# Whole-group instead of within-group sharing of an elementwise product between VectorE and GpSimd in an FP32 interaction kernel

**Trace summary.** How to read it: one execution, slowest core, us unless ns; L and a number is a source line. 1 busy time by engine, 2 the same in 40 slices (tenths; PEclk the granted TensorE clock), 3 DMA queues, 4 the chain that set the end, 5 groups by cost and what they waited for, 6 DMA issues and landing times.

```text
span 992.9 us, 13680 instructions
## 1 busy us (share of the span) xinstructions
PE 961.5 (97%) x4448; PEld 397.3 (40%) x4448; DVE 792.7 (80%) x912; ACT 286.9 (29%) x681; POOL 795.2 (80%) x236
## 2 busy tenths in 40 slices
PE   5778999999999999999999999999999999999997
PEld 4123444444444444444444443444444344444432
DVE  4355888888888888888889888888988888898884
ACT  2221333232232323223232322323332232333211
POOL 2338889888888888888888888888888888888884
PEclk9998999999999999999999999999999999999999
DMA  7433544554554455455445445544554554454340
GB/s 194 141 134 124 207 169 167 219 194 166 193 203 170 168 219 193 159 202 201 167 173 219 190 161 202 200 166 175 219 189 159 205 198 161 182 219 184 147 197 1
DMA packets 27105, 177.14 MB, mean 178 GB/s; under 512 B 3981, under 2 KB 4855, under 8 KB 19148
## 3 DMA queue, kind: packets, MB, share of 16 engines
q1 hardware_dynamic: 27092, 176.97, 48.7%
HBM read 171.45 MB, written 5.51 MB: 178 GB/s over the span
## 4 chain that ended last, share of the span: by engine, by line
PE 92%; issue 4%; POOL 2%; POOLq 1%; ACT 0%; DMA 0%; DVE 0%; SPq 0%
PE ps L342 67%; PE ps L324 10%; PE ps L350 5%; PE ps L311 5%; PE ps L329 4%; POOL prod L702 1%; PE ps L366 1%; POOLq L75 1%; POOL hsplit L688 0%; DMA x0t_sb<-x0t_dram 0%; ACT hpool L470 0%; POOL x0split L205 0%; SPq L271 0%; POOL gbsplit L708 0%; ACT x0split L463 0%
## 5 line engine op out<-in xcount | busy, mean ns | idle before, releaser
L342 PE MATMUL ps<-prod,c 117*64 117x512 f32 (+1 forms) x3072 | 699.2, 603 | 11.1 <-POOL prod L702 11.1
L702 POOL TENSOR_TENSOR prod<-hpool,x0rep 117x1536 f32<-117x1536 f32 (+1 forms) x96 | 381.2, 3989 | 114.8 <-ACT hpool L470 114.8
L702 POOL TENSOR_TENSOR prod<-hpool,h2rep 126x1536 f32<-126x1536 f32 (+2 forms) x96 | 366.5, 3834 | 39.9 <-ACT hpool L470 39.9
L342 PEld LDWEIGHTS ps<-prod,c 117*64 117x64 f32 (+1 forms) x3072 | 216.8, 138 | 395.3 <-issue 374.5
L578 DVE TENSOR_TENSOR prod<-ps,x0rep 117x2048 f32<-117x2048 f32 x96 | 219.3, 2285 | 37.9 <-PE ps L324 36.7
L578 DVE TENSOR_TENSOR prod<-ps,h2rep 117x2048 f32<-117x2048 f32 (+1 forms) x96 | 219.3, 2284 | 26.5 <-PE ps L324 26.5
L470 ACT COPY hpool<-ps 117x512 f32<-117x512 f32 x192 | 106.4, 588 | 455.1 <-PE ps L324 454.4
L324 PE MATMUL ps<-hsplit,sel 104*117 104x512 f32 (+1 forms) x384 | 120.2, 422 | 0.0
L559 DVE TENSOR_TENSOR hsplit<-ps,hsplit 39x256 fp32r<-39x256 f32 x256 | 108.0, 422 | 11.5 <-ACT h3sum L458 5.8
L596 DVE TENSOR_TENSOR prodx<-ps,h2rep 120x512 f32<-120x512 f32 x64 | 41.3, 686 | 81.4 <-PE ps L329 81.4
L455 ACT CAST hsplit<-ps 39x256 fp32r<-39x256 f32 x256 | 93.8, 366 | 10.2 <-PE ps L311 5.2
(11 more groups left out here) (43 smaller groups left out, 235.0 us busy)
## 6 DMA issues: line engine op xcount, KB each, us to landing
h2rep<-h_scratch SPq DMA_DIRECT2D x32, 2016.0 KB
x0rep<-x0h_dram SPq DMA_DIRECT2D x32, 1872.0 KB
h2rep<-h_scratch SPq DMA_DIRECT2D x32, 480.0 KB
x0rep<-x0e_dram SPq DMA_DIRECT2D x32, 468.0 KB
x0t_sb<-x0t_dram SPq DMA_DIRECT2D x64, 156.0 KB, 9.1
h_scratch<-h2full SPq DMA_DIRECT2D x64, 78.0 KB
cw_vt<-cw_dram SPq DMA_DIRECT2D x1, 624.0 KB, 6.3
cw_sb<-cw_dram SPq DMA_DIRECT2D x1, 624.0 KB, 18.7
```

Of the source, the lines that this page charges most:

```text
L342: last = nc.tensor.matmul(acc[side * O:(side + 1) * O, :], weights[0:k, j * TILES + i, :], prod[0:k, t % BUFS, side, i, :], start=(j == 0 ...
L702: nc.gpsimd.tensor_tensor(out=prod[0:k, t % BUFS, 1, own, :], in0=hpool[0:k, t % VGROUPS, :].unsqueeze(1).to_broadcast([k, tiles, N]), in1 ...
```

**Starting point.**

| | before |
|---|---|
| median of three runs | 993.57 us (993.31 to 993.88) |
| the profiled execution, own time | 994.67 us |
| its span | 992.9 us |
| granted TensorE clock, mean | 0.994 |
| TensorE busy | 961.5 us, 97% |
| VectorE busy | 792.7 us, 80% |
| GpSimd busy | 795.2 us, 80% |
| ScalarE busy | 286.9 us, 29% |

**Computes.**

```python
X = X0                                            # (512, 39, 64)
for gw, gb, cw, cb in layers:
    H = einsum('bhd,de->bhe', X0, gw) + gb
    Xn = einsum('bhd,bmd,ohm->bod', H, X, cw) + cb[None, :, None]
    pools.append(Xn.sum(axis=-1))
    X = Xn
y = concatenate(pools, axis=-1) @ fcW.T + fcb     # (512, 1)
```

**Patch.** GpSimd now multiplies all four tiles of the second side of units 0, 1, 2, 4 and 5, and nothing of unit 3. VectorE multiplies both sides of unit 3 from PSUM, and the first side alone of the other units. TensorE waits for GpSimd before the first matmul of a unit, where it waited before the first tile that GpSimd had made. The staging tile `hpool` is indexed by a table, unit 3 needs no copy, and GpSimd's small subtraction `rest_x0` follows unit 2 instead of unit 3.

```diff
@@ -32,7 +32,9 @@
 ONE = F + 1
 
 UNITS = 2 * VGROUPS
-POOL_TILES = (3, 3, 4)
+
+POOL_UNITS = (0, 1, 2, 4, 5)
+HPOOL = {0: 0, 1: 1, 2: 2, 4: 0, 5: 1}
 BUFS = 3
 QUARTERS = 4
 QB = SIDE_B // QUARTERS
@@ -209,6 +211,10 @@
 
             return step.n * UNITS + t + 1
 
+        def pool_to(step, t):
+
+            return step.n * len(POOL_UNITS) + sum(u <= t for u in POOL_UNITS)
+
         def krows(t):
             layer, j = unit(t)
             return KROWS[layer][j]
@@ -247,12 +253,12 @@
 
             def after_unit(step, t):
                 sp.wait_ge(multiplied, units_to(step, t))
-                sp.wait_ge(pool_multiplied, units_to(step, t))
+                sp.wait_ge(pool_multiplied, pool_to(step, t))
 
             def run(step):
                 n = step.n
                 if not isinstance(n, int):
-                    for value in (n + 1, (n + 2) * QUARTERS, (n + 2) * 32, (n + 1) * 16, n * UNITS + 3, n * UNITS + 6, n * 2 + 1, n * 2 + 2):
+                    for value in (n + 1, (n + 2) * QUARTERS, (n + 2) * 32, (n + 1) * 16, n * UNITS + 3, n * UNITS + 6, pool_to(step, 2), pool_to(step, 5), n * 2 + 1, n * 2 + 2):
                         sp.compute_val(value)
                 if step.has_next2:
                     sp.wait_ge(x0_rest, n + 1)
@@ -335,9 +341,9 @@
                 if j == 0:
                     wait(pe, evicted, step.n * EVICTS + layer)
                 pe.wait_ge(multiplied, units_to(step, t))
+                if t in POOL_UNITS:
+                    pe.wait_ge(pool_multiplied, pool_to(step, t))
                 for i in range(TILES):
-                    if i == TILES - POOL_TILES[j]:
-                        pe.wait_ge(pool_multiplied, units_to(step, t))
                     for side in range(2):
                         last = nc.tensor.matmul(acc[side * O:(side + 1) * O, :], weights[0:k, j * TILES + i, :], prod[0:k, t % BUFS, side, i, :],
                                                 start=(j == 0 and i == 0), stop=False)
@@ -465,9 +471,14 @@
             def copy_for_pool(step, t):
                 act.wait_ge(spread, units_to(step, t) * 2)
 
-                wait(act, pool_multiplied, units_to(step, t) - VGROUPS)
+                before = [u for u in POOL_UNITS if HPOOL[u] == HPOOL[t] and u < t]
+                if before:
+                    act.wait_ge(pool_multiplied, pool_to(step, before[-1]))
+                elif not step.first:
+                    last = max(u for u in POOL_UNITS if HPOOL[u] == HPOOL[t])
+                    act.wait_ge(pool_multiplied, (step.n - 1) * len(POOL_UNITS) + POOL_UNITS.index(last) + 1)
                 k = krows(t)
-                nc.scalar.copy(hpool[0:k, t % VGROUPS, :], ring[t][1][0:k, :]).then_inc(hpool_copied, 1)
+                nc.scalar.copy(hpool[0:k, HPOOL[t], :], ring[t][1][0:k, :]).then_inc(hpool_copied, 1)
 
             def evict_x1(step):
                 n = step.n
@@ -495,7 +506,6 @@
                     nc.scalar.copy(cw3_vt[0:H3, cut], vt_banks[c % 2][0:H3, 0:cut.stop - cut.start]).then_inc(vt_copied, 1)
                 copy_for_pool(step, 2)
                 heads(1, hbank, 1, 1)
-                copy_for_pool(step, 3)
                 evict_x1(step)
                 copy_for_pool(step, 4)
                 copy_for_pool(step, 5)
@@ -542,7 +551,7 @@
             for q in range(QUARTERS):
                 heads(q, pairs[1 + q // 2][q % 2], 0, 0)
             act.wait_ge(cols_in, 16)
-            copy_for_pool(Step(0, 0), 0)
+            copy_for_pool(Step(0, 0, first=True), 0)
             act.wait_ge(x0t_1_in, 32)
             head_x0(1, 1)
             steps_of(act, run)
@@ -577,12 +586,10 @@
                 x = reps[layer][0:k, 0:TILES, :]
                 last = nc.vector.tensor_tensor(out=prod[0:k, buf, 0, :, :], in0=ring[t][0][0:k, :].unsqueeze(1).to_broadcast([k, TILES, N]),
                                                in1=x[:, :, 0:N], op=ALU.mult)
-                own = TILES - POOL_TILES[j]
-                if own:
-
-                    dve.wait_ge(hpool_copied, units_to(step, t))
-                    last = nc.vector.tensor_tensor(out=prod[0:k, buf, 1, 0:own, :], in0=ring[t][1][0:k, :].unsqueeze(1).to_broadcast([k, own, N]),
-                                                   in1=x[:, 0:own, N:2 * N], op=ALU.mult)
+                if t not in POOL_UNITS:
+                    dve.wait_ge(spread, units_to(step, t) * 2)
+                    last = nc.vector.tensor_tensor(out=prod[0:k, buf, 1, :, :], in0=ring[t][1][0:k, :].unsqueeze(1).to_broadcast([k, TILES, N]),
+                                                   in1=x[:, :, N:2 * N], op=ALU.mult)
                 last.then_inc(multiplied, 1)
 
             def multiply_extra(step, layer):
@@ -690,18 +697,17 @@
 
             def run(step):
                 n = step.n
-                for t in range(UNITS):
+                for t in POOL_UNITS:
                     layer, j = unit(t)
-                    k, tiles = krows(t), POOL_TILES[j]
-                    own = slice(TILES - tiles, TILES)
-                    if j == 0:
+                    k = krows(t)
+                    if t in (POOL_UNITS[0], POOL_UNITS[3]):
                         pool.wait_ge(rep_in[layer], (n + 1) * 16)
                     if not (step.first and t < BUFS):
                         pool.wait_ge(contracted, units_to(step, t) - BUFS)
-                    pool.wait_ge(hpool_copied, units_to(step, t))
-                    nc.gpsimd.tensor_tensor(out=prod[0:k, t % BUFS, 1, own, :], in0=hpool[0:k, t % VGROUPS, :].unsqueeze(1).to_broadcast([k, tiles, N]),
-                                            in1=reps[layer][0:k, own, N:2 * N], op=ALU.mult).then_inc(pool_multiplied, 1)
-                    if t == 3 and step.has_next2:
+                    pool.wait_ge(hpool_copied, pool_to(step, t))
+                    nc.gpsimd.tensor_tensor(out=prod[0:k, t % BUFS, 1, :, :], in0=hpool[0:k, HPOOL[t], :].unsqueeze(1).to_broadcast([k, TILES, N]),
+                                            in1=reps[layer][0:k, 0:TILES, N:2 * N], op=ALU.mult).then_inc(pool_multiplied, 1)
+                    if t == 2 and step.has_next2:
                         rest_x0(pool, nc.gpsimd, n + 2, step.buf)
 
             pool.wait_ge(gb_head, 1)
```

**Predicted.** The prediction took TensorE to bound the kernel and added stalls of about 1.5 us (unit 1) and 1.0 us (unit 4): 2.5 us in each of 31 steps, 77 us, hence 1071 us, range 1055 to 1086 us.

**After the run.** Run time went up by 7.7%.

The changed kernel takes 1068.72 us (median of four runs, 1068.29 to 1070.88), against 993.44 us for the kernel before in the same runs: a ratio of 1.0765, 95% interval 1.0749 to 1.0781. It is 75 us slower. The profiled execution's span went from 992.9 to 1066.9 us, and the mean granted TensorE clock from 0.994 to 0.992.

What follows compares the result with a forecast made beforehand.

Steps and rivals of the forecast that it cites:

- TensorE bounds the kernel: Whole kernel: TensorE sets the pace, busy for 961.5 of 992.9 us, with the multiplying engines just ahead of it.
- The later spreads and copies: Rest of each step: later spreads shift with TensorE, so nothing of the stalls is regained.
- The stall ahead of unit 1: Unit 1, each step: GpSimd starts as TensorE begins unit 0; the full product takes 5.02 us, stalling TensorE about 1.5 us.
- The stall ahead of unit 4: Unit 4, each step: TensorE wants it 3.5 us after beginning unit 3; the product takes 4.57 us, stalling about 1.0 us.
- This hold-up: Unit 3: VectorE's products may hold up the fourth quarter of H, but inside the wait for unit 4; nothing added.
- Units 0, 2 and 5 just in time: Units 0, 2 and 5: each multiplied across a stretch of spreads, so their full products should cause no stall.
- The sum: Stalls of units 1 and 4 together: 2.5 us in each of 31 steps, 77 us, hence 1071 us.
- The other side: Products finish sooner, stalls vanish, about 991 us; chance 0.02 of faster by over 0.2%, 0.02 of within 0.2%.
- The relief of VectorE: VectorE, each step: loses four one-tile products, gains one full product, about even; leaves about 991 us if stalls vanish.

**Why the prediction was right, and which terms of it were off.**

The changed kernel took 1068.7 us, 75 us more than the 993.4 us of before; 1071 us was forecast, with 1055 to 1086 us as the range.

**The main cause.** GpSimd needs 4.55 us for a whole product of four tiles. For units 1 and 4 it starts about when TensorE could start the contraction ahead (0.05 us earlier in the kernel before), and that contraction takes 3.49 us until the next may begin. TensorE now needs the whole product before its first matmul of the unit, so it waits ahead of unit 1 and of unit 4, in every step: the step grew from 29.00 to 31.25 us. Dividing unit 1's product between the engines again, and nothing else, brought the changed kernel to 1034.4 us; dividing unit 4's as well brought it to 1013.8 us. The reverse holds too: giving unit 1's fourth tile to GpSimd in the kernel before, and nothing else, raised it from 992.8 to 1030.4 us. What counts is the delay of one product, not the work: GpSimd's busy time fell from 795.2 to 788.9 us while the kernel became 75 us slower. Each of these changes moved the tile and the place of TensorE's wait together. No run gave GpSimd all four tiles in two instructions with a signal each, which would let TensorE begin on the first half after about 2.4 us (an estimate, from 3.47 us for three tiles and 4.55 for four); so it is not shown that GpSimd's share must stay at three tiles, only that one instruction of four tiles is too late.

**TensorE bounds the kernel.** This held: it was busy for 961.5 of 992.9 us before and had no wait at all between 200 and 800 us. The gaps put into it went to the end almost in full: 2.32 us of them in a step that grew by 2.25 us. The later spreads and copies, which follow TensorE's order, shifted with it, as forecast.

**The stall ahead of unit 1.** It was forecast as 1.5 us and is 1.12 us. The mis-sized term is the length of the product: the 5.02 us of a full product against x0rep was taken over from unit 2 to unit 1. That length belongs to the place and not to the shape. In the kernel before, unit 2's product began while VectorE's product of x1 and t, with both inputs in SBUF, was unfinished. In the changed kernel, unit 1's product begins 2.5 us ahead of that instruction and takes 4.55 us; it is again unit 2's that is long. With VectorE's product of x1 and t left out, all full products against x0rep took 4552 ns on average instead of 4702, and the kernel took 1068.4 us, no less than with it. The Trainium skill, GPSIMD Engine Reference, "3.1 Elementwise — side-by-side cycle accounting", gives 4497 ns on GpSimd and 2293 ns on VectorE for an fp32 add of two tensors with 2048 elements; the products of 2048 elements here come close, with means of 4552 to 4565 ns where nothing lengthened them, and of 2285 ns.

**The stall ahead of unit 4.** It was forecast as 1.0 us and is 1.20 us from the spreads on (9.70 us to the spreads behind unit 4, where 8.50 us were enough). The product itself has the forecast length, and so has the contraction that covers it (3.49 us for 3.5). What the forecast lacked are three small terms: GpSimd starts 1.50 us after the spreads instead of 1.42, TensorE follows 0.06 us after the product's end, and the stretch behind the wait is 0.05 us longer. It shows in the trace as two gaps of 0.60 us, since VectorE's double product of unit 3 holds up the fourth quarter of H, and with it unit 3, by 0.60 us; GpSimd's product of unit 4 then starts 0.58 us ahead of unit 3's contraction. This hold-up was forecast to fall inside the wait for unit 4. It does: with the rests of the third quarter of H made between VectorE's two products of unit 3, and nothing else changed, the first gap closed, the second grew by as much, and the kernel took 1069.9 us. Only where units 1 and 4 were divided again did the same move pay, 1013.8 to 998.1 us. So the changed kernel has two delays side by side there, and the longer one hid the other.

**Units 0, 2 and 5 just in time.** This held: GpSimd makes them whole in the kernel of 998.1 us too, whose step is 29.02 us, against 29.00 us before. Only unit 0 is new in this, as units 2 and 5 were whole before. The closest is unit 2, whose product ends 0.14 us before its contraction begins in the changed kernel.

**The sum.** It was 2.5 us in each of 31 steps, 77 us; the trace has 70.2 us over those steps, 2.26 us in each, and 3.9 us in the first step, which the sum had left out. There, no earlier step covers GpSimd: unit 0's contraction waited 3.48 us for the longer product and began at 33.13 instead of 31.08 us. These errors have opposite signs (unit 1 too high, unit 4 and the first step too low), and that the total came closer than its terms is luck.

**The other side.** A kernel of about 991 us needed the stalls to vanish. They are there in every step of the trace. The relief of VectorE did not come about either: its busy time rose from 792.7 to 835.9 us, as its product of x1 and t now took 2.60 us on average instead of 1.04. More relief would have been worth nothing: with that instruction left out of every step, the changed kernel still took 1068.4 us.

**What to carry to other kernels.**

Two engines that share a product within each group are each done sooner than one that makes the whole in one instruction; sharing by whole groups can keep the sums of work alike and still delay every single group. Before moving work to a slower engine, compare the time from its start to its result with the time that the consumer spends on what lies between, group by group: here 4.55 us against 3.5 us cost 37.6 us for a single tile per step, at 81% of GpSimd's time. A duration is read from an instruction in the same neighbourhood, not from its shape alone, and a repair that shows no gain may only be standing behind a longer wait.

**What the runs showed of the hardware.**

VectorE's product with two SBUF inputs (of x1 and t, 128x512, L610) does not slow down by a share beside GpSimd; it ends at a fixed distance behind the GpSimd product that was running when it came: 0.55 us in all 31 steps in which one was running, in the kernel before and in the changed one. All its durations in the changed kernel (ns: min/median/max), and in the kernel with unit 1 divided again:

```profile
L610 DVE TENSOR_TENSOR x2g<-x_sb,t_sb x32: 691/2628/3786, 97.4 to 1062.4; 128x512 f32<-128x512 f32 x32
```

```profile
L616 DVE TENSOR_TENSOR x2g<-x_sb,t_sb x32: 693/1012/2091, 98.0 to 1027.8; 128x512 f32<-128x512 f32 x32
```

The shortest, 0.69 us, is the last step's, where no GpSimd product was running. In the changed kernel one starts at 503.79 us, GpSimd's product of unit 1 ends at 505.88, and it ends at 506.42. In the kernel before one ran from 528.95 to 529.97 us, beside a product that began at 525.95 and took 3.48. The time spent waiting is recorded as busy time of VectorE. GpSimd's next product is then 0.45 us longer, 5.0 us instead of 4.55. VectorE's products that read one input from PSUM stayed at 2.28 us beside GpSimd in every kernel. The Trainium skill, SBUF — State Buffer, "SBUF: two separate sides", describes the pair of ports that the two engines share as "an exclusive lock, not a bandwidth split", taken by a VectorE instruction with two SBUF inputs against a GpSimd one that reads SBUF; these times agree with it, since VectorE's instruction ended only behind GpSimd's.
